# A language-model tower with mixture of experts: one block instead of two, and shared experts of ten groups inside the first stage

## The chip, the cores and the metric

The kernel runs on one core of a Trainium2 chip. The metric is the device time of one execution in microseconds (us), the median of the runs. A core has TensorE (PE; the loading of its weights is shown as PEld), VectorE (DVE), ScalarE (ACT), GpSimd (POOL) and SyncE (SP, here a queue that only starts DMAs). Each takes its instructions in order; they wait for one another by semaphores.

## What is computed

8192 tokens (64 sequences of 128) of width 256 pass through two transformer layers with ReLU feed-forward of width 1024, one gated slot attention, and one mixture of experts. What matters here is the last part:

```
scores = softmax(xf @ router_w);  topk_scores, topk_idx = top_k(scores, 2)
y_e    = (silu(x @ gate_w[e]) * (x @ up_w[e])) @ down_w[e]        # 8 experts, two per token
routed = sum over the token's two experts of score * y_e
shared = (silu(x @ shared_gate_w) * (x @ shared_up_w)) @ shared_down_w   # width 512: two blocks
out    = h + shared + routed
```

with x the layer-normed h.

## The kernel before

**Work and tiles.** A group is two sequences, 256 tokens; there are 32 groups. Every activation is a tile of 128 partitions x 512 f32, cut from one large SBUF tensor, `arena` (66 slots), so nearly every tile has this name in the profile. Products are f16 pairs: a value is split into a high and a low f16 part, and three of the four partial products are added. A product of 256x256 by 256 tokens is 12 matmuls of 256 columns. PSUM has 8 banks of 128x512 f32.

**First stage.** A group passes through layer 0, layer 1, slot attention, and the start of the mixture: norm, router, choice of two experts, rank (its place among the tokens of that expert), and four indirect stores of its rows into `xs_by_expert` (scat). `keep_h` and `keep_x` store h and the f16 pairs of the normed rows to DRAM. These are steps such as `up2.0/P`: name, layer, engine letter (P PE, A ACT, D DVE, G POOL, S SP). `schedule()` (L188) is a list scheduler that runs when the kernel is built: each step has an assumed duration, steps it comes after, and later users that must be gone before its tile is rewritten. It takes again and again the step that can begin first; among those that can begin at the same time it takes the lowest `turn_of`: 16 us per group less the longest path that remains. The result is a fixed order of instructions for every engine, and the PSUM bank of every product. Groups thus overlap, about four at a time, and towards the end they drain.

**Block end.** All this is one `nc.Block()` whose end joins all engines, after SP and POOL have waited for their DMAs (L785, L1213). A second block has the rest.

**Tables.** DVE computes from the counts where each expert's tiles begin (`tables`, L1674 to L1698), which rows and weights each of the 71 tiles of 256 rows gathers, and (`y_rows`, L1702 to L1709, at tile 8) where each token finds its two results.

**Tile stage.** Per tile POOL gathers rows (L1523, twice) and weights (L1515), PE transposes (L1564), ACT and DVE make the high and low parts (L1624, L1713), PE computes gate and up (L1555, 24 matmuls), ACT tanh (L1630), DVE glu and mul (L1718, L1723), ACT high (L1636), DVE low (L1728), PE down (L1605, 12 matmuls), ACT takes the result (L1642), and SP stores it (L1498). In step n PE runs the transposes of n+1, gate and up of n, down of n-1. The weights of the shared experts are loaded at tile 4 (L1495).

**Shared steps.** Then 64 steps of the same form, without transposes, two per group (the two blocks of the shared experts), on the stored pairs (L1484). After a group's second step DVE adds h (`add_shared`, L1735), and one group later `combine` (L1745) adds the two gathered expert rows, each multiplied by its score, in four SCALAR_TENSOR_TENSORs of 128x256. POOL gathers them (L1545, four per group) into two buffers, once the last tile's results are stored. SP stores the output (L1506).

## Time and profile before

| | |
|---|---|
| runs | 2339.23, 2339.39, 2340.0 us, median 2339.39 |
| profiled execution | 2339.8 us, its span 2338.1 us |
| mean granted clock of TensorE | 0.964 |
| PE busy | 2176.6 us, 93% of the span |
| DVE busy | 1783.2 us, 76% |
| POOL busy | 1499.7 us, 64% |
| ACT busy | 1321.0 us, 56% |
| shares of PE in the chain that ended last | L1555 7%, L1605 4% |

Times in all rows are from the start of the span. Busy is the time in which an engine had an instruction; the granted clock is TensorE's, 1.00 being 2.4 GHz and 0.50 being 1.2 GHz. A square bracket behind a row gives the idle time of the engine just before it and what ended it.

### The profile page before, as it was taken

What the parts mean: (1) busy time and instruction counts of PE and PEld (TensorE: products, weight loads), DVE (VectorE), ACT (ScalarE), POOL (GpSimd) and SP (SyncE); (2) the same over time, 40 slices, a digit from 0 to 9 for tenths busy, and PEclk for the clock granted to TensorE, in tenths of its full rate; (3) what the DMA queues carried; (4) which work ended last, traced back from release to release, by engine and by line L of the source; (5) the groups of instructions that cost most, each with busy time, mean ns of one, the idle gap of its engine ahead of it and who ended that gap; (6) DMA issues with size and microseconds to landing.
All of it is one profiled execution on the core that took longest, in us unless ns stands there. A gap on an engine that the chain in (4) does not pass through costs nothing. (4 is left out here: it accounts for less than half of the span.)

```text
span 2338.1 us, 52020 instructions
## 1 busy us (share of the span) xinstructions
PE 2176.6 (93%) x19045; PEld 1919.6 (82%) x19045; DVE 1783.2 (76%) x4281; ACT 1321.0 (56%) x2963; POOL 1499.7 (64%) x1349
## 2 busy tenths in 40 slices
PE   3389999999999999999999999999829999999998
PEld 2278888888888888888888888888618888998887
DVE  3456778888888888888888888889736666667777
ACT  3456666667666676666666667666404545543222
POOL 0288867777777777777777776764326666644444
PEclk8599999999999999999999999999759999999999
DMA  5800011221112211122211221122326557345554
GB/s 174 301 13 8 10 51 60 70 95 69 64 60 71 101 61 64 60 73 92 68 64 60 71 100 58 60 94 79 137 95 222 182 167 248 121 109 168 171 160 148
DMA packets 132986, 238.46 MB, mean 102 GB/s; under 512 B 22528, under 2 KB 63424, under 8 KB 132736
## 3 DMA queue, kind: packets, MB, share of 16 engines
q1 hardware_dynamic: 95856, 152.62, 18.8%
q0 software_dynamic: 32400, 81.06, 11.7%
q8 instruction: 155, 2.54, 0.5%
q10 hardware_dynamic: 4480, 1.46, 0.3%
q14 instruction: 95, 0.78, 0.1%
HBM read 134.92 MB, written 135.53 MB: 116 GB/s over the span
## 5 line engine op out<-in xcount | busy, mean ns | idle before, releaser
L1052 ACT ACTIVATE arena<-bank,bupc 128x256 f32<-128x256 f32 (+1 forms) x1024 | 392.4, 490 | 166.5 <-PE bank L793 164.9
L1555 PE MATMUL bank<-arena 128*128 128x256 f16 x3240 | 377.9, 273 | 0.0
L883 PE MATMUL bank<-Wdn,arena 128*128 128x256 f16 x3072 | 368.8, 273 | 1.5 <-DVE arena L1362 1.1
L793 PE MATMUL bank<-arena,Wup 128*128 128x256 f16 x3072 | 362.8, 273 | 3.8 <-DVE arena L1263 3.8
L1159 POOL TENSOR_TENSOR arena<-arena,gb 128x512 f32<-128x512 f32 x256 | 352.2, 1376 | 13.1
L1555 PEld LDWEIGHTS bank<-arena 128*128 128x128 f16 x3240 | 318.1, 98 | 37.0
L793 PEld LDWEIGHTS bank<-arena,Wup 128*128 128x128 f16 x3072 | 300.3, 99 | 39.3 <-DVE arena L1263 3.3
L883 PEld LDWEIGHTS bank<-Wdn,arena 128*128 128x128 f16 x3072 | 299.2, 99 | 38.9 <-issue 1.5
L1154 POOL TENSOR_SCALAR arena<-arena,mv_o,rstd_o 128x256 f32<-128x256 f32 x128 | 183.3, 1436 | 206.8 <-issue 197.4
L1008 ACT ACTIVATE arena<-bank 128x512 f32<-128x512 f32 (+2 forms) x352 | 196.8, 562 | 104.9 <-PE bank L793 58.4
L1301 DVE TENSOR_TENSOR arena<-arena 128x512 f16<-128x512 f32 x256 | 190.2, 751 | 55.1 <-ACT arena L1052 53.6
L1636 ACT ACTIVATE arena<-arena 128x512 f16<-128x512 f32 x135 | 85.1, 630 | 258.5 <-DVE arena L1723 258.5
L1545 POOL DMA_INDIRECT arena<-y_by_slot,yidx x128 | 122.2, 955 | 145.3 <-DVE arena L1745 94.5
L1605 PE MATMUL bank<-arena 128*128 128x256 f16 x1620 | 200.3, 274 | 4.8 <-DVE arena L1728 4.8
L821 PE MATMUL bank<-ident,arena 128*128 128x128 f32 x1152 | 164.8, 279 | 35.9 <-DVE arena L1269 18.0
L1209 POOL DMA_INDIRECT xs_by_expert<-arena,cur x128 | 133.1, 1040 | 83.2 <-issue 60.4
L1154 POOL TENSOR_SCALAR arena<-arena,mv_m,rstd_m 128x256 f32<-128x256 f32 x128 | 175.8, 1384 | 5.6 <-PE bank L984 2.8
L1605 PEld LDWEIGHTS bank<-arena 128*128 128x128 f16 x1620 | 157.8, 98 | 25.5 <-DVE arena L1728 5.6
L1523 POOL DMA_INDIRECT arena<-xs_by_expert,ridx x142 | 135.0, 951 | 62.1 <-issue 42.4
L821 PEld LDWEIGHTS bank<-ident,arena 128*128 128x128 f32 x1152 | 136.0, 144 | 47.2 <-DVE arena L1269 19.2
L1728 DVE TENSOR_TENSOR arena<-arena 128x512 f16<-128x512 f32 x135 | 93.5, 692 | 94.0 <-ACT arena L1636 94.0
L952 PE MATMUL bank<-arena 128*128 128x64 f32 x1024 | 126.8, 279 | 4.7 <-DVE arena L1362 3.0
(206 smaller groups left out, 4375.9 us busy)
## 6 DMA issues: line engine op xcount, KB each, us to landing
xs_by_expert<-zero SPq DMA_DIRECT2D x32, 2048.0 KB, 7.9
y_by_slot<-arena SPq DMA_DIRECT2D x71, 256.0 KB, 2.3
h_rows<-arena SPq DMA_DIRECT2D x32, 256.0 KB, 2.2
x_pairs<-arena SPq DMA_DIRECT2D x32, 256.0 KB, 2.0
arena<-x_pairs SPq DMA_DIRECT2D x32, 256.0 KB, 2.9
arena<-h_rows SPq DMA_DIRECT2D x32, 256.0 KB, 3.7
out<-arena SPq DMA_DIRECT2D x32, 256.0 KB, 2.2
expert_weights<-arena SPq DMA_DIRECT2D x10, 768.0 KB, 5.2
```

The source lines that it names most:

```text
L793: i = pe.matmul(dst, lhs, rhs, start=(n == 0), stop=(n == len(pairs) - 1))
L821: i = pe.transpose(ps(g, name)[:, k * GT + j * P:k * GT + (j + 1) * P], src[:, j, k * P:(k + 1) * P], ident[:])
L883: i = pe.matmul(ps(g, n)[:, j * D:(j + 1) * D], xa[:, k, j * P:(j + 1) * P], wa[:, k], start=q + j + k + p == 0, stop=q == 3 and j == G - ...
L1008: act.activation(dst, ps(g, name)[:] if src is None else src, ACT.Copy, **kw).then_inc(free[BANK[name, g]], 1)
L1052: i = act.activation(dst[:, m], ps(g, n)[:, m * GT:(m + 1) * GT], ACT.Relu, scale=IWS, bias=bupc[:, l, 2 * q + m:2 * q + m + 1])
L1154: i = pool.tensor_scalar(dst[:, j], src[:, j], mv[:, j, 0:1], rstd[:, j:j + 1], ALU.subtract, ALU.mult)
L1159: pool.tensor_tensor(dst, dst, gb[:, l, n:n + 1].to_broadcast([P, G, D]), op).then_inc(sem, 1)
L1209: pool.indirect_dma_start(xs, bass.IndirectOffsetOnAxis(cur4[:, k:k + 1], 0), XN[:, j], None).then_inc(xs_stored, 16)
L1301: dve.tensor_tensor(flat(AP[l][(4 * g + q) % NAP][:, 1]), flat(RT[l][q % 2]), flat(AP[l][(4 * g + q) % NAP][:, 0]), ALU.subtract).then_inc ...
L1523: pool.indirect_dma_start(XR[i % NXR][:, j], None, xs, bass.IndirectOffsetOnAxis(ridx[:, i, j:j + 1], 0)).then_inc(xr_ready[i % NXR], 16)
L1555: i = pe.matmul(dst, lhs, rhs, start=(n == 0), stop=(n == len(pairs) - 1))
L1605: i = pe.matmul(bank[6 + use % 2][:, j * D:(j + 1) * D], h[:, c, k, j * P:(j + 1) * P], w[:, 2, a, k], start=opens and q == 0, stop=shuts ...
```

## The change

1. **One block.** The block end between the stages is gone. The code of the later stages is the same, wrapped in functions that each engine calls when it has issued its first-stage order. What the block's end ensured is now waited for one by one: POOL waits for the scattered rows, h and pairs before the first gather; PE waits until the banks' last users are done.
2. **Early groups.** For the first ten groups (`NEARLY = 10`) the shared experts are computed as steps of the first stage's order. `ews/S` loads the shared weights, and may start only after the last group's o1 of layer 0, since its tiles lie where layer 0's were; SP also waits there for that step. Per group: `eload/S` (pairs and h), `eg`, `eu`, `ed` on PE, `et`, `eh` on ACT, `el`, `em`, `ew`, `ey` on DVE, and `estore/S`, which stores h plus shared to DRAM. Their turn is 10000 plus the group: they are taken only where nothing else can begin as early.
3. **Tables as steps.** Three steps `tab0`, `tab1`, `tab2` on DVE after the last rank; `y_rows` is the third.
4. **Last stage.** 44 shared steps for 22 groups. The 32 groups are joined with their gathered rows in an order that mixes early and late groups (`PLACES`, `JOIN`): early, late, late, early, and so on; some steps without an add have a join of their own. An early group's sum is loaded from DRAM by SP. ACT multiplies the gathered rows by their scores (`weigh`, four ACTIVATEs of 128x256 per group, ahead of `high` in the step), and DVE adds them in two TENSOR_TENSORs of 128x512, linked. There are three gather buffers instead of two, four for the sums instead of three.
5. **Rank products in f16.** `member`, `strict` and `ones` are f16.
6. Several semaphores are merged; `affine` on POOL becomes `scale` and `shift_` with the same instructions.

```diff
+NEARLY = 10
+def early_rows():
+    rows = [("ews/S", 6.0, [], []),
+            ("eload/S", 3.0, ["keep_x/S", "keep_h/S", "ews/S"], [("eu1/P", 3), ("estore/S", 3)])]
+    for b in range(2):
+        rows += [(f"eg{b}/P", 1.35, ["eload/S"], []),
+                 (f"eu{b}/P", 1.35, [f"eg{b}/P"], []),
+                 (f"et{b}/A", .65, [f"eg{b}/P"], [(f"el{b}/D", 1)]),
+                 (f"el{b}/D", .72, [f"et{b}/A"], [(f"eh{b}/A", 1), (f"ew{b}/D", 1)]),
+                 (f"em{b}/D", .72, [f"el{b}/D", f"eu{b}/P"], []),
+                 (f"eh{b}/A", .65, [f"em{b}/D"], [(f"ed{b}/P", 1)]),
+                 (f"ew{b}/D", .72, [f"eh{b}/A"], []),
+                 (f"ed{b}/P", 1.35, [f"ew{b}/D"] + ([f"ed0/P"] if b else []), [])]
+    rows += [("ey/D", .72, ["ed1/P"], []), ("estore/S", 2.5, ["ey/D"], [])]
+    return rows + [(f"tab{n}/D", 4.0, [f"tab{n - 1}/D"] if n else [], []) for n in range(3)]
+ONCE = {"gp/A": ("stage/D",), "B0/D": ("stage/D",), "B1/D": ("stage/D",), "ews/S": ("o1.0/G",), "tab0/D": ("rank/D",)}
...
     def turn_of(at, g):
-        return 4.0 * g - 120.0 if at[:5] == "stage" else PACE * g - rest[at]
+        if at[:5] == "stage":
+            return 4.0 * g - 120.0
+        return 1e4 + g if at[0] == "e" and "." not in at else PACE * g - rest[at]
...
-        member = sb("member", [P, G, NE])
+        member = sb("member", [P, G, NE], F16)
-        strict = sb("strict", [P, P])
-        ones = sb("ones", [P, P])
+        strict = sb("strict", [P, P], F16)
+        ones = sb("ones", [P, P], F16)
...
+        NLATE = NG - NEARLY
+        NS = NT + NSH * NLATE
+        PLACES = [n for u in range(NLATE) for n in (([u // 2] if u % 2 == 0 and u // 2 < NEARLY else []) + [NEARLY + u])]
+        PLACE = {g: n for n, g in enumerate(PLACES)}
+        JOIN, joined = {}, 0
+        for n in range(NT + 3, NS + 1):
+            if joined < PLACE[NEARLY + (n - 3 - NT) // NSH]:
+                JOIN[n] = [joined]
+                joined += 1
+        JOIN[NS + 1] = list(range(joined, NG))
...
+            def weigh(n):
+                act.wait_ge(yg_ready[n % NYG], 16 * G * 2 * (n // NYG + 1))
+                for j in range(G):
+                    for c in range(2):
+                        k = (PLACES[n] * G + j) * 2 + c
+                        y = YG[n % NYG][:, j, c]
+                        i = act.activation(y, y, ACT.Copy, scale=GATE[:, k:k + 1])
+                i.then_inc(yg_scaled, 1)
...
+                a = ACC[n % NAC]
+                link(dve.tensor_tensor(a, a, YG[n % NYG][:, :, 0], ALU.add))
+                dve.tensor_tensor(a, a, YG[n % NYG][:, :, 1], ALU.add).then_inc(comb_done, 1)
...
+                    elif at == "ews/S":
+                        sp.wait_ge(out_step[0], NG)
+                        for n in range(NSH):
+                            sp.dma_start(WS_[:, n].rearrange("p w a k d -> p (w a k d)"),
+                                         wtab[(NE + n) * P:(NE + n + 1) * P, :]).then_inc(ws_ready, 16)
+                    elif at == "eload/S":
+                        sp.wait_ge(xp_stored, 16 * (g + 1))
+                        sp.wait_ge(ho_stored, 16 * (g + 1))
+                        if g >= NHB:
+                            sp.wait_ge(*filled(g - NHB, "eu1"))
+                            sp.wait_ge(es_stored, 16 * (g - NHB + 1))
...
+                    elif at == "estore/S":
+                        sp.wait_ge(*taken(g, "ey"))
+                        sp.dma_start(ad[g], flat(HB[g % NHB])).then_inc(es_stored, 16)
+                later_stages_sp(sp)
```

## Rows read from the trace of the kernel before

**Rows 1.** Table of stretches: us, then busy us and records of each engine.
```profile
core 0: us, PE busy (x) PEld busy (x) DVE busy (x) ACT busy (x) POOL busy (x), PEclk, DMA share, GB/s
1556.00:1640.00 84.00, 81.07 (x709) 68.83 (x707) 77.17 (x213) 54.00 (x122) 49.03 (x46) 1.00 0.27 94
1640.00:1720.00 80.00, 56.01 (x336) 46.66 (x336) 54.84 (x177) 27.49 (x58) 21.45 (x24) 0.66 0.32 114
1720.00:1754.20 34.20, 1.99 (x8) 1.56 (x9) 10.38 (x31) 0.60 (x1) 11.12 (x12) 0.50 0.33 107
...
1760.00:2070.00 310.00, 302.96 (x2753) 271.47 (x2751) 194.77 (x284) 158.55 (x276) 195.74 (x201) 1.00 0.58 179
2070.00:2328.00 258.00, 255.96 (x2342) 227.82 (x2340) 198.19 (x347) 78.70 (x134) 120.11 (x126) 1.00 0.51 157
```

**Rows 2.** Timeline around the block's end: start, us, engine, line.
```profile
1719.94 0.17 DVE L1446 CAST cur<-rank 128x4 int32<-128x4 f32 x1
...
1734.24 0.17 DVE L1674 SCALAR_TENSOR_TENSOR cnt<-iota,base 128x8 f32<-128x8 f32 x1 [13.99 <-PEq L750]
...
1744.39 0.20 DVE L1698 CAST widx<-wrow 128x72 int32<-128x72 f32 x1
...
1748.95 1.12 PE L1564 MATMUL bank<-ident,arena 128*128 128x128 f32 x4 [29.90 <-DMA arena<-xs_by_expert,ridx]
...
1754.23 4.90 PE L1555 MATMUL bank<-arena 128*128 128x256 f16 x24
```

**Rows 3.** Chain that ended last, in order of time: start, us, what.
```profile
1759.57 2.62 PE bank L1555 x24
```

**Rows 4.** Timeline of DVE in the shared steps, add to add.
```profile
2307.62 0.69 DVE L1735 SCALAR_TENSOR_TENSOR arena<-bank,arena 128x512 f32<-128x512 f32 x1
...
2308.22 1.79 DVE L1745 SCALAR_TENSOR_TENSOR arena<-arena,GATE 128x256 f32<-128x256 f32 x4
...
2309.93 0.68 DVE L1718 SCALAR_TENSOR_TENSOR arena<-arena,bank 128x512 f32<-128x512 f32 x1
...
2315.50 0.69 DVE L1735 SCALAR_TENSOR_TENSOR arena<-bank,arena 128x512 f32<-128x512 f32 x1
```

**Rows 5.** Line L1728: durations in ns (min/median/max), first and last start.
```profile
L1728 DVE TENSOR_TENSOR arena<-arena x135: 691/692/707, 1760.6 to 2327.9; 128x512 f16<-128x512 f32 x135
```

**Rows 6.** Timeline of POOL: the last group's o1 of layer 0.
```profile
1553.62 2.73 POOL L1154 TENSOR_SCALAR arena<-arena,mv_o,rstd_o 128x256 f32<-128x256 f32 x2 [6.93 <-issue]
```

**Rows 7.** Timeline of the tile stage: waits of PE, and y_rows on DVE.
```profile
1786.63 0.66 PE L1564 MATMUL bank<-ident,arena 128*128 128x128 f32 x4 [1.29 <-DMA arena<-xs_by_expert,ridx]
...
1793.52 0.22 DVE L1702 TENSOR_SCALAR yidx<-SIDX 128x128 int32<-128x128 int32 x1
...
1798.22 0.29 DVE L1709 TENSOR_TENSOR yidx<-SIDX,arena 128x128 int32<-128x128 int32 x1
...
1801.35 0.83 PE L1605 MATMUL bank<-arena 128*128 128x256 f16 x6 [2.11 <-DVE arena L1728]
```

**Rows 8.** Line L1110: an ACTIVATE of 128x256 from SBUF.
```profile
L1110 ACT ACTIVATE arena<-arena x64: 400/464/468, 307.6 to 1700.2; 128x256 f32<-128x256 f32 x64
```

**Rows 9.** Timeline of the first shared steps.
```profile
2086.27 1.36 POOL L1545 DMA_INDIRECT arena<-y_by_slot,yidx  x1 [0.30 <-issue]
...
2088.36 1.47 PE L1605 MATMUL bank<-arena 128*128 128x256 f16 x12
```

**Rows 10.** Line L1545, the gathers: durations, waits (us, times), landing.
```profile
L1545 POOL DMA_INDIRECT arena<-y_by_slot,yidx x128: 940/946/1454, 2081.6 to 2329.8; - x128
...
  DVE arena L1745: 94.5, 30
...
DMA to landing us min/median/max: 2.7/3.5/4.7
```

**Rows 11.** Line L1376: a TENSOR_TENSOR of 128x512 f32 within SBUF.
```profile
L1376 DVE TENSOR_TENSOR arena<-arena x32: 675/682/1346, 275.2 to 1686.4; 128x512 f32<-128x512 f32 x32
```

**Rows 12.** Timeline of PE, saturated: the rank products and what follows.
```profile
1039.18 0.29 PE L983 MATMUL bank<-member,strict 128*128 128x16 f32 x2
...
1039.55 1.47 PE L883 MATMUL bank<-Wdn,arena 128*128 128x256 f16 x12
```

More of the change, by code:

```diff
@@ L168 @@
 OPENS |= {f"{n}/P": [n] for n in ("gx", "q", "k", "fv0", "fv1", "st", "gz", "gp", "o", "ot", "w", "mx")}
+OPENS |= {f"{n}{b}/P": [f"{n}{b}"] for b in range(2) for n in ("eg", "eu")} | {"ed0/P": ["ey"]}
 SHUTS = {f"{n}.{l}/A": f"{n}.{l}" for l in range(2) for n in ("x", "t", "v", "pt", "up0", "up1", "up2", "up3")}
@@ L188, in way @@
         if at not in rest:
-            rest[at] = us[at] + max((way(f) + HOP[at[-1]] for f in follow[at]), default=0.0)
+            rest[at] = us[at] + max((way(f) + HOP[at[-1]] for f in follow[at] if f != "eload/S"), default=0.0)
         return rest[at]
@@ L201, in begin @@
         for n in after[at]:
-            if (n, g) not in end:
+            c = min(g, groups[n] - 1)
+            if (n, c) not in end:
                 return None
-            t = max(t, end[n, g] + HOP[n[-1]])
+            t = max(t, end[n, c] + HOP[n[-1]])
         for n, c in gone[at]:
@@ L209, in begin @@
                 t = max(t, end[n, g - c] + HOP[n[-1]])
-        if g == 0 and at in ("gp/A", "B0/D", "B1/D"):
-            if ("stage/D", groups["stage/D"] - 1) not in end:
+        if g == 0 and at in ONCE:
+            n, c = ONCE[at][0], groups[ONCE[at][0]] - 1
+            if (n, c) not in end:
                 return None
-            t = max(t, end["stage/D", groups["stage/D"] - 1] + HOP["D"])
+            t = max(t, end[n, c] + HOP[n[-1]])
         need = len(OPENS.get(at, ()))
@@ L504, in build @@
         dve_step = sem("dve_step")
+        pool_step = sem("pool_step")
+        ex_ready = [sem(f"early_rows_loaded{n}") for n in range(NHB)]
+        et_ready = sem("early_tanh_ready")
+        eh_ready = sem("early_high_ready")
+        el_ready = sem("early_low_ready")
+        es_stored = sem("early_rows_stored")
+        ed_half = sem("early_down_half_done")
         ws_ready = sem("shared_weights_ready")
@@ L550, in att_dst @@
             return Wao[:, a, k]
+        steps = [0]
         cols = [(nwc[:, 0], norm_w), (nwc[:, 1], gnorm_w)]
@@ new lines, in later_stages_dve, with link, x_low, glu @@
+        def later_stages_dve(dve):
+            def link(ins):
+                steps[0] += 1
+                ins.then_inc(dve_step, 1)
+                dve.wait_ge(dve_step, steps[0])
+            def x_low(i):
+                dve.wait_ge(xh_ready, i + 1)
+                dve.tensor_tensor(XT[i % 2][:, 1].rearrange("p k t -> p (k t)"), bank[i % 2][:],
+                                  XT[i % 2][:, 0].rearrange("p k t -> p (k t)"), ALU.subtract).then_inc(xl_ready, 1)
+            def glu(n):
+                dve.wait_ge(me_ready, n + 1)
+                dve.scalar_tensor_tensor(MA[n % 2], ME[n % 2], 1.0, bank[2 + n % 2][:], ALU.add, ALU.mult).then_inc(glu_done, 1)
+            def mul(n):
+                dve.wait_ge(u_full, n + 1)
+                dve.wait_ge(glu_done, n + 1)
+                dve.scalar_tensor_tensor(MA[n % 2], bank[4 + n % 2][:], 0.5 * IWS * IWS, MA[n % 2], ALU.mult,
+                                         ALU.mult).then_inc(mul_done, 1)
+            def low(n):
+                dve.wait_ge(mh_ready, n + 1)
+                dve.tensor_tensor(flat(MP[n % 2][:, 1]), MA[n % 2], flat(MP[n % 2][:, 0]), ALU.subtract).then_inc(ml_ready, 1)
+            def add_shared(u):
+                n = PLACE[NEARLY + u]
+                dve.wait_ge(down_done, NT + NSH * (u + 1))
+                dve.wait_ge(hb_ready[u % NHB], 16 * (u // NHB + 1))
+                if n >= NAC:
+                    dve.wait_ge(out_stored[n % NAC], 16 * (n // NAC))
+                dve.scalar_tensor_tensor(flat(ACC[n % NAC]), bank[6 + (NT + u) % 2][:], IWS, flat(HB[u % NHB]), ALU.mult,
+                                         ALU.add).then_inc(acc_done, 1)
+            def combine(n):
+                g = PLACES[n]
+                if g < NEARLY:
+                    dve.wait_ge(ae_ready, 16 * (g + 1))
+                else:
+                    dve.wait_ge(acc_done, g - NEARLY + 1)
+                dve.wait_ge(yg_scaled, n + 1)
+                a = ACC[n % NAC]
+                link(dve.tensor_tensor(a, a, YG[n % NYG][:, :, 0], ALU.add))
+                dve.tensor_tensor(a, a, YG[n % NYG][:, :, 1], ALU.add).then_inc(comb_done, 1)
+            x_low(0)
+            for n in range(NS + 1):
+                if n >= 1:
+                    low(n - 1)
+                if n + 1 < NT:
+                    x_low(n + 1)
+                u, b = divmod(n - 2 - NT, NSH)
+                if n - 2 >= NT and b == NSH - 1:
+                    add_shared(u)
+                for k in JOIN.get(n, ()):
+                    combine(k)
+                if n < NS:
+                    glu(n)
+                    mul(n)
+            add_shared(NLATE - 1)
+            for k in JOIN[NS + 1]:
+                combine(k)
```

696 lines of the change are left out of this document (367 added, 329 removed).

## The prediction

> **What bounds the kernel now.** I read the table of stretches first: mean granted clock, busy time of each engine, records of PE [rows 1]. Three things are to be seen. In 1556 to 1640 us PE is busy 81.1 of 84 us: the first stage is bound by TensorE. In 1640 to 1720 it is busy 56.0 of 80 us at a mean granted clock of 0.66, and in 1720 to 1754 only 2.0 of 34 us at 0.50: the first stage drains, its last groups being chains of short steps, and then nothing is left for PE. From 1760 on it is busy again: 303.0 of 310 us in the expert tiles, 256.0 of 258 in the shared steps.
>
> The order of time around the gap [rows 2] says what fills the 34 us: the last rank leaves DVE at 1719.94, the table arithmetic starts at 1734.24 behind the block's end, lasts to 1744.59, then come row gathers, the first transposes (1748.95), and the first products at 1754.23 at half clock: 24 in 4.90 us, against 2.62 for the next 24 from 1759.57 [rows 3].
>
> So a PE hole of a good 110 us lies ahead of work that PE does later at its bound: a shared group costs 7.88 us at the end of the kernel (add to add two steps on, 2307.62 to 2315.50 [rows 4]), and ten cost 78.8 us.
>
> **How big the hole is.** Saturated, a record of PE takes 81.07/709 = 0.114 us [rows 1]. The 336 records of 1640 to 1720 and the 8 after them are 39 us of work at full clock, in 114.2 us. That leaves 75 us, 2.9 us before 1640 and 2.3 us from the half-clock products: 80 us, for 78.8 us of early work. On PE it would just fit. But each early group also needs seven DVE operations of 0.69 us (el, em, ew twice, and ey; they are the operations of L1718, L1723, L1728 and L1735 [rows 5]): 4.8 us, 48 us for ten, plus the 4.9 us of y_rows, which moves there. DVE's idle time is 84 - 77.2 = 6.8, 80 - 54.8 = 25.2 and 34.2 - 10.4 = 23.8 us [rows 1]: 56 us for 53. Both engines would have to be filled almost wholly, by steps that form chains of six hops, in an order fixed beforehand. I don't expect that.
>
> **The change, part by part.** The sum is of the profiled execution, span 2338.1 us; its time is 2339.8, 1.7 above, and the median of the runs is 2339.39.
>
> 1. *Ten groups leave the last stage*: -78.8 us [rows 4].
>
> 2. *What they cost in the drain.* They can't begin before the last group's o1 of the first layer, which starts at 1553.62 and takes 2.73 us [rows 6], and the loads of the two shared experts and of the first rows; say 1565. From there to the last rank DVE has some 30 us idle. The early steps have the lowest rank, and these pauses are short, so I take two thirds: 20 us, four groups. The last rank itself I leave at 1720. Against it: an early step can't be broken off, so a late group's step finds up to 1.31 us (PE) or 0.69 us (DVE) ahead of it; half of that for some 16 PE steps, and less often for some 25 of DVE, is 10 us or so. For it: PE's records took 56.0 us where 38.4 would do at full clock, 17.6 us too long, about half on the last group's chain, and with filled gaps the clock stays up. I set these equal; each alone would move the end by 8 to 10 us. Then six groups remain at 1720: 6 x 7.88 = 47.3 us. They cover the tables (15 us of DVE with y_rows), the scatter's landing and the row gathers, which end before 1750 even if slowed. The tables are chains of linked operations that stand in DVE's queue in lumps (10.4 us in two, 4.9 in one), while PE is two steps of 1.31 us ahead: 4 us lost. End of early work 1771.3. Then PE goes through transposes, ACT and DVE before its first product (four records, then one operation of at most 0.7 us on each, and hops: 2.5 us), 2.62 us of product and 0.44 of transposes: second products at 1776.9 where they now start at 1759.57: +17.3 us. Cover gone: with no group done by 1720 this is +48.8, with six done +1.6.
>
> 3. *Tile stage.* y_rows (1793.52 to 1798.5) stalls PE 2.11 us at 1801.35; the shared experts' load stands ahead of a row gather that PE waits 1.29 us for [rows 7]. Both move away: -3.4 us (between 0 and -4.5). The other memory waits of the tiles stay.
>
> 4. *First join.* ScalarE weighs the gathered rows with four ACTIVATEs of 128x256. The same shape takes 0.40 to 0.46 us [rows 8], so 1.7 us, placed ahead of high of the step. The first is due two steps earlier than the first combine now. Group 0's last gather is issued at 2086.27 [rows 9] and lands 3.5 us later [rows 10], 2089.8; weigh to 2091.5, then high and low with hops, 1.4: PE's down products come at 2092.9 where they now come at 2088.36 [rows 9]. +4.5 us, once (0 to 7: later steps may take part of it).
>
> 5. *Later joins.* Now the shared stage is a tie between PE (72 products, 7.87 us) and the loop of DVE and ACT (low, add, combine, glu, mul, high), 7.88 us. A combine takes 1.71 us of it (2308.22 to 2309.93) [rows 4]. The new one is two TENSOR_TENSORs of 128x512, 0.68 us each [rows 11] and a link: 1.4. But there are 32 joins for 22 groups: per four steps three joins (4.2 us) where there were two (3.4 us): +0.8 us, in ten such rounds 8 us, less 1.5 us that PE is ahead at first: +6.5. Ends: 0, if the slack of the other steps takes it, and +10, if weigh, 1.7 us ahead of high, delays that too. The last two combines are shorter by 0.3 us each: -0.6.
>
> 6. *Rank products in 16 bit.* strict, ones and member become f16. Now the two products are four records in 0.37 us (1039.18 to 1039.55) [rows 12], since f32 gives two each. At one each, two records of 0.09 us go: 0.18 us per group, on PE at its bound, 31 times: -5.6 us (0 to -8).
>
> 7. *At nothing.* Ten loads of pairs and rows, ten stores and ten loads of sums: the DMA share is 0.32 in the drain and 0.33 behind it [rows 1], and SP waits there anyway. SP waits on each ey with nothing urgent behind it but the stores of later groups; without that cover it would cost a store's landing per group, some 2 to 3.5 us. Merged semaphores, the split of affine, the arena's layout: the same instructions.
>
> Span: 2338.1 - 78.8 + 17.3 - 3.4 + 4.5 + 6.5 - 0.6 - 5.6 = 2278.0, and with 1.7 around it, less 0.4 from profiled run to median, **2279 us**.
>
> **Rivals.** *(A) The hole is filled wholly*, six groups done by 1720: part 2 is +1.6: 2264 us. For it: PE's and DVE's idle time both just suffice, the clock comes back. Against: chains and fixed order. *(B) The early work comes late*: hardly one group is done by 1720, because the planner's order gives DVE, 91% busy in 1556 to 1640, to the late groups, or because the early steps push the last rank out as far as they fill. Then +45: 2307 us. In this case the change does half of what it says: the steps hide only the tables. *(C) Gathers slower than their joins.* POOL needs 4 x 1.25 us per group, 160 us for 32, in a stage of now 173 + 11 us. One gather took 1.45 us instead of 0.95 [rows 10]; if each of the two adds of a join did that to one, 6.0 us per group, 192 us: +8: 2288 us. The Trainium skill, GPSIMD Engine Reference, section 8 (Key points), says that GpSimd shares its SBUF interfaces with VectorE and contends with DVE instructions that have two SBUF inputs, as the new adds do; by that rule this is the case to expect. The trace speaks against a large effect: the median is 0.95 us [rows 10] although every step has a two-input L1728 [rows 5]. *(D) Slower than before*: joins wait for gathers one by one, as now, where POOL sits 94.5 us for combines [rows 10] and a group takes 7.88 us whatever PE does. With 32 groups after the last tile that is 252 us against my 184: +68: 2347 us. It needs a round trip of 3 buffers that takes over 3 x 7.7 us; issue, landing, weigh and combine sum up to 5 + 3.5 + 1.7 + 1.4 = 11.6 us, so it is unlikely.
>
> **How the numbers follow.** Forecast 0.47, A 0.24, B 0.20, C 0.05, D 0.04. The range takes in A with part 5 at its lower end (2257) and B (2307). It leaves out D and the tails of A and B. A measurement of this kernel tells a change of 0.2%, 4.7 us, from none. All but D are faster by more than that; between them little lies: faster 0.95, same 0.01, slower 0.04.
>
> **What would show it.** In the table of stretches: PE near full and granted clock 1.00 from 1640 to the first tile; first tile's products at about 1772 (A: 1757, B: over 1795). Of the ten ey, four before the last rank. The last rank between 1712 and 1730. In the tiles no pause at the second weight round. ACT waiting some 6 us ahead of the first weigh, and then pairs of shared steps of 7.9 and 8.6 us in turn; POOL's wait for combines falls from 94.5 us to under 30. Rank: two records in 0.2 us. I would be wrong if PE's queue stood still behind an early product that waits for DVE, with PE's idle time in the drain as large as now; or if the last rank came later by more than 20 us.

## The result and the profile after

| | before | after |
|---|---|---|
| median of four runs | 2339.31 us | 2284.99 us |
| all runs | 2336.58 to 2340.00 | 2280.73 to 2285.98 |
| ratio, with its 95% interval | | 0.9766 (0.9749 to 0.9783) |
| profiled execution, its span | 2339.8, 2338.1 | 2284.49, 2282.4 |
| mean granted clock of TensorE | 0.964 | 0.984 |

The kernel became 54.3 us faster. The forecast of 2279 us was 6 us too low; the range of 2257 to 2307 held the time. The table of stretches of the kernel after, columns as in [rows 1]:

```profile
1556.00:1640.00 84.00, 80.30 (x701) 68.00 (x700) 74.82 (x204) 52.77 (x113) 46.45 (x44) 1.00 0.32 116
1640.00:1720.00 80.00, 75.46 (x677) 65.47 (x678) 69.83 (x185) 36.07 (x73) 18.00 (x19) 0.98 0.40 138
1720.00:1760.00 40.00, 27.73 (x211) 22.22 (x209) 29.52 (x76) 6.98 (x12) 13.82 (x13) 0.86 0.47 155
...
1780.00:2090.00 310.00, 306.77 (x2796) 275.74 (x2794) 192.36 (x280) 160.62 (x278) 193.17 (x199) 1.00 0.56 178
2090.00:2262.00 172.00, 161.89 (x1469) 142.38 (x1468) 128.47 (x198) 95.62 (x199) 126.03 (x121) 1.00 0.67 206
```

In 1640 to 1720 PE has 677 records where [rows 1] had 336, and the granted clock is 0.98 where it was 0.66. The hole that is left lies behind 1720: 27.7 of 40 us busy at 0.86. The last stage, 161.9 of 172 us, is a little less full than before (256.0 of 258).

The timeline of PE from the last rank products to the first products of the tile stage (start, us, what, and in brackets the idle time before it and what ended it):

```profile
1723.68 0.17 PE L1374 MATMUL bank<-member,strict 128*128 128x16 f16 x1
1723.71 0.17 PE L1375 MATMUL bank<-member,ones 128*128 128x16 f16 x1
1723.73 6.71 PE L1184 MATMUL bank<-arena 128*128 128x256 f16 x60
1732.48 4.09 PE L1184 MATMUL bank<-arena 128*128 128x256 f16 x36 [2.04 <-issue]
1737.56 1.49 PE L1395 MATMUL bank<-arena 128*128 128x256 f16 x12 [0.98 <-DVE arena L1915]
1743.12 2.74 PE L1395 MATMUL bank<-arena 128*128 128x256 f16 x12 [4.08 <-DVE arena L1915]
...
1756.47 2.72 PE L1184 MATMUL bank<-arena 128*128 128x256 f16 x12 [5.17 <-issue]
...
1768.86 2.79 PE L1395 MATMUL bank<-arena 128*128 128x256 f16 x24 [1.45 <-DVE arena L1915]
1772.44 1.09 PE L900 MATMUL bank<-ident,arena 128*128 128x128 f32 x8 [0.78 <-DVE arena L1918]
1774.51 1.70 PE L891 MATMUL bank<-arena 128*128 128x256 f16 x14 [0.97 <-DVE arena L1013]
```

L1184 and L1395 are early gate and up, and early down. PE pauses seven times in these rows, 15.5 us in all, and behind the two longest pauses 12 matmuls take 2.7 us, where 1.47 us is their time at full clock. From the last rank products to the last early product (1771.65) it is 47.9 us, in which PE does 252 of the 720 records of the early groups, 28.7 us of work at 0.114 us each; the other 19 us are five of the pauses (13.7 us) and the low clock. Of the ten `ey` (L1918), the first at 1672.22, five lie ahead of the last rank (L1889) and the sixth just behind it. Timeline of DVE there, with `y_rows` (L1114 to L1121) and the low part of an early step (L1915) behind it:

```profile
1716.29 0.68 DVE L1918 SCALAR_TENSOR_TENSOR arena<-bank,arena 128x512 f32<-128x512 f32 x1
...
1724.78 0.17 DVE L1889 CAST cur<-rank 128x4 int32<-128x4 f32 x1
...
1725.12 0.69 DVE L1918 SCALAR_TENSOR_TENSOR arena<-bank,arena 128x512 f32<-128x512 f32 x1
...
1737.42 0.22 DVE L1114 TENSOR_SCALAR yidx<-SIDX 128x128 int32<-128x128 int32 x1
...
1742.17 0.29 DVE L1121 TENSOR_TENSOR yidx<-SIDX,arena 128x128 int32<-128x128 int32 x1
1742.38 0.68 DVE L1915 TENSOR_TENSOR arena<-arena 128x512 f16<-128x512 f32 x1
```

PE's pause of 4.08 us, up to 1743.12, ends behind this last row. Two pauses, of 2.04 and 5.17 us, have no releaser in the profile; SP's queue shows their cause. The timeline of SP behind the last rank, issues of DMAs:

```profile
1746.62 0.32 SPq L1176 DMA_DIRECT2D h_with_shared<-arena  x1
1750.85 0.32 SPq L1172 DMA_DIRECT2D arena<-x_pairs  x1
1751.21 0.43 SPq L1173 DMA_DIRECT2D arena<-h_rows  x1
```

The load of a group's pairs (L1172) starts 4.23 us after the store of a sum (L1176), since it waits until the store three groups back has landed (`es_stored`). The early gate product waits for the pairs and for h (L1173) on one semaphore, and h landed 5.17 us after its issue:

```profile
L1173 SPq DMA_DIRECT2D arena<-h_rows x1: 430/430/430, 1751.2 to 1751.2; - x1
...
DMA to landing us min/median/max: 5.2/5.2/5.2
```

That is 1756.38, and PE's products begin at 1756.47: here is the pause of 5.17 us. The one of 2.04 us ends in the same way, with the h loaded at 1728.85, which landed at 1732.39, 0.09 us ahead of PE.

What the span gained, by the landmarks of the two profiles:

| stretch | before | after | difference |
|---|---|---|---|
| start to the first rank | 361.0 | 360.1 | -0.9 |
| to the last group's o1 of layer 0 | 1192.6 | 1184.8 | -7.8 |
| to the last rank | 166.3 | 179.9 | +13.6 |
| to the second products of the tile stage | 39.6 | 52.8 | +13.2 |
| to ACT's take of the last tile's result | 318.6 | 314.0 | -4.5 |
| to the last down product | 250.5 | 183.3 | -67.2 |
| to the end | 9.5 | 7.5 | -2.0 |

The sum is -55.6 us, with rounding, of 55.7.

### The profile page after: what moved, and what is told of

It is laid out like the page before. It is cut to its first block and busy times, and to the rows that moved or that the text cites. A ratio compares the mean times of both kernels' runs of the same rounds, so it can differ in the third digit from the quotient of the medians.

```text
span 2282.4 us, 52030 instructions
## 1 busy us (share of the span) xinstructions
PE 2152.0 (94%) x18981; PEld 1894.2 (83%) x18981; DVE 1765.2 (77%) x4217; ACT 1371.3 (60%) x3091; POOL 1506.6 (66%) x1349
## 5 line engine op out<-in xcount | busy, mean ns | idle before, releaser
L1184 PE MATMUL bank<-arena,Wup 128*128 128x256 f16 x3072 | 363.0, 273 | 3.8 <-DVE arena L1706 3.8
L1184 PEld LDWEIGHTS bank<-arena,Wup 128*128 128x128 f16 x3072 | 300.0, 98 | 39.2 <-DVE arena L1706 3.1
L891 PE MATMUL bank<-arena 128*128 128x256 f16 x2760 | 320.3, 273 | 7.6 <-DMA arena<-x_pairs 6.5
L891 PEld LDWEIGHTS bank<-arena 128*128 128x128 f16 x2760 | 269.0, 98 | 40.8 <-DMA arena<-x_pairs 9.1
L1744 DVE TENSOR_TENSOR arena<-arena 128x512 f16<-128x512 f32 x256 | 185.5, 733 | 49.9 <-ACT arena L1472 48.3
L1654 POOL DMA_INDIRECT xs_by_expert<-arena,cur x128 | 127.5, 996 | 95.0 <-issue 66.7
L1212 PE MATMUL bank<-ident,arena 128*128 128x128 f32 x1152 | 161.9, 276 | 25.7 <-DVE arena L1712 18.3
L941 PE MATMUL bank<-arena 128*128 128x256 f16 x1380 | 169.6, 273 | 5.9 <-DVE arena L1028 5.9
L882 POOL DMA_INDIRECT arena<-y_by_slot,yidx x128 | 134.1, 1048 | 61.4 <-issue 38.7
L975 ACT ACTIVATE arena<-arena 128x512 f16<-128x512 f32 x115 | 72.5, 630 | 168.8 <-DVE arena L1023 168.4
L941 PEld LDWEIGHTS bank<-arena 128*128 128x128 f16 x1380 | 134.5, 98 | 22.6 <-DVE arena L1028 6.7
L1028 DVE TENSOR_TENSOR arena<-arena 128x512 f16<-128x512 f32 x115 | 79.6, 692 | 85.2 <-ACT arena L975 85.2
## 6 DMA issues: line engine op xcount, KB each, us to landing
y_by_slot<-arena SPq DMA_DIRECT2D x71, 256.0 KB, 2.3
h_rows<-arena SPq DMA_DIRECT2D x32, 256.0 KB, 2.1
x_pairs<-arena SPq DMA_DIRECT2D x32, 256.0 KB, 2.0
arena<-x_pairs SPq DMA_DIRECT2D x32, 256.0 KB, 4.7
arena<-h_rows SPq DMA_DIRECT2D x32, 256.0 KB, 5.0
out<-arena SPq DMA_DIRECT2D x32, 256.0 KB, 2.8
```

The costliest lines, as they stand in the source:

```text
L891: i = pe.matmul(dst, lhs, rhs, start=(n == 0), stop=(n == len(pairs) - 1))
L941: i = pe.matmul(bank[6 + use % 2][:, j * D:(j + 1) * D], h[:, c, k, j * P:(j + 1) * P], w[:, 2, a, k], start=opens and q == 0, stop=shuts ...
L1184: i = pe.matmul(dst, lhs, rhs, start=(n == 0), stop=(n == len(pairs) - 1))
L1212: i = pe.transpose(ps(g, name)[:, k * GT + j * P:k * GT + (j + 1) * P], src[:, j, k * P:(k + 1) * P], ident[:])
L1744: dve.tensor_tensor(flat(AP[l][(4 * g + q) % NAP][:, 1]), flat(RT[l][q % 2]), flat(AP[l][(4 * g + q) % NAP][:, 0]), ALU.subtract).then_inc ...
```

## The experiments

All are edits of the kernel after, and each computes the whole result. The theory at this point: the hole takes in five groups ahead of the last rank; the early steps push that rank out by some 14 us; behind it, work and waits (the store-to-load round trip, DVE's lump of `y_rows`) go by turns; and the last stage pays one late join and then its DVE and ACT loop. The rivals: most of the gain is due to the block end and the 16-bit rank rather than to the early groups; the drain costs the same wherever the early steps stand; the last stage is limited by something else. The runs of one kernel spread by 2 to 9 us (rank in 32 bit by 14, the kernel before by 7 to 11), so that less than 3 us between two medians says nothing by itself. The kernel before ran beside them in three sets, with medians of 2342.93 (rank in 32 bit, no, five and late early groups), 2340.28 and 2339.01 us; differences between kernels are given in medians, and taken by the ratios they would shift by up to 3 us. The profiled executions differ by up to 5.5 us already at the first rank (356.7 to 362.2 us); so intervals between landmarks are compared.

**Rank in 32 bit.** The rank products back in f32 (point 5 of the change, part 6 of the prediction).

```diff
-        member = sb("member", [P, G, NE], F16)
+        member = sb("member", [P, G, NE])
-        strict = sb("strict", [P, P], F16)
-        ones = sb("ones", [P, P], F16)
+        strict = sb("strict", [P, P])
+        ones = sb("ones", [P, P])
```

> The changed kernel with member, strict and ones back in f32. Theory: the rank products were worth more than the 5.6 us of the prediction; the last group's o1 of layer 0 came 8.7 us earlier after the change (1544.90 against 1553.62), and this is all of it. So that o1 goes back to 1553 +-1 and the time to about 2293 us, 8 us above the changed kernel. Rival: the 8.7 us come from the merged semaphores or the start-up, then o1 stays at 1545 and the time at 2285.

Measured: 2292.23 us, ratio to before 0.9808 (0.9768 to 0.9849), 7.2 above the kernel after. Its timeline of PE at the last rank:

```profile
1730.43 0.29 PE L1374 MATMUL bank<-member,strict 128*128 128x16 f32 x2
1730.57 0.37 PE L1375 MATMUL bank<-member,ones 128*128 128x16 f32 x2
1730.79 3.44 PE L1184 MATMUL bank<-arena 128*128 128x256 f16 x30
```

0.36 us from the first to the next work, against 0.05 in the rows of after. From the first rank to the last group's o1 it takes 1193.0 us, as before (1192.6), and the kernel after 1184.8: 8 us over 31 groups, 0.26 each. The term is real and was put 2 us too low.

**No early groups.** The one block alone.

```diff
-NEARLY = 10
+NEARLY = 0
...
-            sp.wait_ge(es_stored, 16 * NEARLY)
-            sp.wait_ge(*filled(NEARLY - 1, "eu1"))
```

> The changed kernel with no early group (NEARLY = 0): one block, tables as steps, all 32 groups in the last stage with the new joins, 64 shared steps. Theory: without early steps the last rank is not pushed: o1 of the last group at 1545, rank 166 us later, at 1711; the tables then start at once instead of 14 us later, so that the first products come some 21 us after the rank, at 1732 (before: 1754). The time is 2317 us: 22 us below before, 32 above the change. Rival: if pushing is not by the early steps, the rank stays at 1725 and the time is 2331.

Measured: 2313.64 us, 0.9884 (0.9857 to 0.9911). So of the 54.3 us about half, 25.7 us, comes without any early group (the 8 us of the rank among it), and 28.7 us from the ten. The rank is at 1708.5, 166.5 us after o1, as before (166.3). Its timeline of PE:

```profile
1707.33 0.18 PE L1373 MATMUL bank<-member,ones 128*128 128x16 f16 x1
1725.23 1.09 PE L898 MATMUL bank<-ident,arena 128*128 128x128 f32 x4 [17.72 <-DMA arena<-xs_by_expert,ridx]
1732.61 1.08 PE L898 MATMUL bank<-ident,arena 128*128 128x128 f32 x4 [6.29 <-DMA arena<-xs_by_expert,ridx]
1733.48 4.40 PE L889 MATMUL bank<-arena 128*128 128x256 f16 x24
...
1738.15 2.78 PE L889 MATMUL bank<-arena 128*128 128x256 f16 x24
```

Without the block end the way from the last rank to the second products is 29.7 us instead of 39.6. By landmarks, this profiled execution is 26.4 us shorter than that of the kernel before: 9.9 on this way, 7.4 up to the last group's o1 (the rank), 3.0 from the second products to the last down product, 2.0 at the end, and 4.3 ahead of the first rank, where it is chance.

**Five early groups.**

```diff
-NEARLY = 10
+NEARLY = 5
```

> The changed kernel with five early groups instead of ten. Theory: all five are done by the last rank, which comes at 1721 to 1725; PE then has nothing to do beside the tables, first products 21 us after the rank, at 1744, 30 us earlier than with ten, and 5 x 7.87 = 39 us more in the last stage: 2294 us. Rival: if the late groups are pushed by the number of early steps that stand in the order and not by those of before the rank, the rank comes earlier than 1721 and the time nears 2285.

Measured: 2295.08 us, 0.9799 (0.9773 to 0.9826). The first five groups bring 18.6 us (3.7 each), the next five 10.1 (2.0 each), each for 7.88 us of PE work [rows 4]. The last rank is at 1722.66, and PE is idle 17.7 and 6.3 us for the first gathered rows, as without early groups. So the second five fill that pause, and the first five push the rank already (175.7 us after o1).

**Early steps behind the last rank.** The same ten groups, barred from all of the drain.

```diff
-ONCE = {..., "ews/S": ("o1.0/G",), ...}
+ONCE = {..., "ews/S": ("rank/D",), ...}
```

> The changed kernel with the load of the shared weights, and so all early steps, only after the last rank. Theory: last rank at 1711, then ten groups one after the other, 79 us plus some 10 for table lumps and load round trips: second products at 1805 instead of 1777.6, time 2313 us. Rival: if early steps inside the drain only push the drain out as far as they fill it (they gain nothing there), this kernel is as fast as the changed one, 2285.

Measured: 2316.68 us, 0.989 (0.9864 to 0.9917), 3 us over the kernel with no early groups. The rank is at 1712.1, 165.6 us after o1, and the second products at 1810.6. This is rival B built outright (2307 in the prediction; it comes out 10 above that). Behind the last rank ten early groups are worth nothing on net; begun in the drain, 28.7 us. The table of stretches of this kernel, where PE has 326 records in the drain at a clock of 0.63:

```profile
1640.00:1720.00 80.00, 54.70 (x326) 44.69 (x325) 56.11 (x187) 23.50 (x52) 21.27 (x23) 0.63 0.39 142
```

**A planner that protects the late groups.** It takes an early step only if no other step could begin before its end.

```diff
+            can = [c for c in can if turn_of(c[2], todo[c[2]]) < 1e4 or not any(
+                turn_of(o, todo[o]) < 1e4 and u < c[0] + us[c[2]] for u, _, o in can)]
```

> The changed kernel, but the planner takes an early step only where no step of the other kind on the same engine could begin before its end. Theory: the five early groups ahead of the last rank push it out by 13 us since they can't be broken off; now nearly none is there, the rank comes 168 us after the last o1 of layer 0 (before 166, changed 180), nine groups are left for behind it, and the time is 2308 us. Rival: an early step ahead of the rank costs as much as it saves, then 2285.

Measured: 2306.27 us, 0.9858 (0.9835 to 0.988). The last rank comes at 1710.5, 164.8 us after o1: the push is gone, 15 us. But the second products come at 1797.2, 20 us later than in the kernel after. The stretch of the drain:

```profile
1640.00:1720.00 80.00, 62.93 (x502) 53.33 (x501) 65.23 (x206) 28.56 (x60) 23.02 (x23) 0.89 0.32 113
```

175 records fewer than after, or 20 us at 0.114. To push the rank was the right bargain: what the gaps take in is worth more than the rank's delay.

**Loads of pairs and h apart.** Only the pairs' buffer has to be free when the pairs are loaded; only h has to wait for the store. `ehold/S` is a step of its own, and `ey` waits for it.

```diff
-            ("eload/S", 3.0, ["keep_x/S", "keep_h/S", "ews/S"], [("eu1/P", 3), ("estore/S", 3)])]
+            ("eload/S", 2.0, ["keep_x/S", "ews/S"], [("eu1/P", 3)]),
+            ("ehold/S", 2.0, ["keep_h/S", "eload/S"], [("estore/S", 3)])]
...
```

> The changed kernel with eload split: the load of the pairs waits only for the products three groups back, the load of h, a step of its own, for the store of the sum. Theory: PE's waits of 5.2 and 2.0 us ahead of an early gate product (1756.47, 1732.48) are the round trip store, landing, load, and go; with the half clock they bring, 7 to 8 us: 2277 us. Rival: DVE's table lumps and the chain of the early steps are late at the same place, so the time stays within 2 us of 2285.

Measured: 2273.83 us, 0.9723 (0.9705 to 0.9741), 11.2 below the kernel after; the intervals don't touch. The second products come at 1767.56 instead of 1777.57, though the last rank is at 1730.5. Its timeline of PE behind it:

```profile
1730.73 10.64 PE L1187 MATMUL bank<-arena 128*128 128x256 f16 x96
1743.58 2.72 PE L1187 MATMUL bank<-arena 128*128 128x256 f16 x12 [2.21 <-DVE arena L1914]
1750.35 5.70 PE L1398 MATMUL bank<-arena 128*128 128x256 f16 x36 [4.05 <-DVE arena L1910]
```

No pause without a releaser is left (two of 2.04 and 5.17 us before); 96 matmuls run in one piece. What remains are waits for early operations of DVE that stand behind its lumps, the tables (L1914) and `y_rows` (L1910). Seven of the 11.2 us are these two pauses. The split also changes the planner's order: 192 of the 720 early records are left behind the last rank instead of 252, and the rank itself comes 184.3 us after o1 instead of 179.9. How much of the other four is due to this order, and how much to the clock and to products that no longer wait for h, was not separated.

**`y_rows` back at tile 8.**

```diff
-    return rows + [(f"tab{n}/D", 4.0, [f"tab{n - 1}/D"] if n else [], []) for n in range(3)]
+    return rows + [(f"tab{n}/D", 4.0, [f"tab{n - 1}/D"] if n else [], []) for n in range(2)]
```

with the call of `tables(dve, 2)` at step 8 and the threshold of `tab_ready`.

> The changed kernel with y_rows back at tile 8 of the tile stage. Theory: its 4.9 us on DVE cost PE 4.1 us in the drain (wait at 1743.12) and some 2 us of half clock, but 2.1 us at tile 8: 2281 us. Rival (the prediction's part 3: hidden in the drain): 2.1 us dearer, 2287 us.

Measured: 2281.61 us, 0.9755 (0.9736 to 0.9773), 3.4 below the kernel after, at the edge of what is told. The second products come at 1771.70, 5.9 sooner. The 5 us of `y_rows` in the drain (1737.42 to 1742.46) cost PE the 4.08 us ahead of 1743.12; at tile 8 they cost 2.11 before [rows 7]. From the second products to the last down product it now takes 499.9 us instead of 497.3. So part 3's gain in the tiles was given back in the drain, with a little more.

**Pairs loaded one place sooner in the last stage.** In the kernel after SP issues a load of pairs behind the output store of the join before it.

```diff
+            ahead = 0
             for n, g in enumerate(PLACES):
                 u = g - NEARLY
+                while ahead + NHB < NLATE and PLACE[NEARLY + ahead] <= n + 1:
+                    sp.wait_ge(u_full, NT + NSH * (ahead + 1))
+                    load_x(ahead + NHB)
+                    ahead += 1
                 if u >= 0 and u + NHB < NLATE:
-                    sp.wait_ge(u_full, NT + NSH * (u + 1))
-                    load_x(u + NHB)
```

> The changed kernel with one place more of lead for SP's loads of pairs in the last stage: they no longer stand behind the combine and the store of the place before. Theory: the last stage's loss beyond the first join is 6.5 us of PE's waits for x_pairs, not the loop of DVE and ACT that the prediction had; these go, 2279 us. Rival (the prediction's part 5): the loop of DVE and ACT is as slow as the pairs are late, PE then waits for DVE instead, 2285 us.

Measured: 2285.16 us, 0.9776 (0.9756 to 0.9795), no gain: the rival holds. (Its profiled execution, 2280.16 us, is its fastest. Of the 4.3 us by which its span is below that of the kernel after, 3.3 lie ahead of the first rank, and from the second products to the end it gains nothing: 505.2 us against 504.8.) The waits of PE behind the first join, first in the kernel after:

```profile
PE bank L891 <- DMA arena<-x_pairs: 6.5, 8, 1.9
PE bank L941 <- DVE arena L1028: 0.7, 1, 0.7
```

and in this kernel (L944 is down, L1031 low):

```profile
PE bank L944 <- DVE arena L1031: 4.8, 8, 2.1
PE bank L894 <- DMA arena<-x_pairs: 0.6, 1, 0.6
```

The loads' wait went, and one for DVE came in its place. Two of its rounds in PE's timeline:

```profile
2196.64 1.48 PE L944 MATMUL bank<-arena 128*128 128x256 f16 x12 [0.42 <-DVE arena L1031]
...
2212.95 1.48 PE L944 MATMUL bank<-arena 128*128 128x256 f16 x12 [0.41 <-DVE arena L1031]
```

A round of four steps takes 16.31 us where PE's work is two of 7.87, 15.74: 0.57 over, in the prediction's part 5 +0.8. The two kinds of wait together fell only from 7.2 to 5.4 us. DVE's timeline in it shows the loop: every idle time is 0.70 us, ahead of low, for ACT's high, and there are three pairs of adds in four steps:

```profile
2199.28 0.69 DVE L1039 SCALAR_TENSOR_TENSOR arena<-bank,arena 128x512 f32<-128x512 f32 x1
2199.88 0.68 DVE L1050 TENSOR_TENSOR arena<-arena 128x512 f32<-128x512 f32 x1
2200.60 0.69 DVE L1051 TENSOR_TENSOR arena<-arena 128x512 f32<-128x512 f32 x1
2201.21 0.68 DVE L1021 SCALAR_TENSOR_TENSOR arena<-arena,bank 128x512 f32<-128x512 f32 x1
2201.99 0.69 DVE L1026 SCALAR_TENSOR_TENSOR arena<-bank,arena 128x512 f32<-128x512 f32 x1
2203.38 0.69 DVE L1031 TENSOR_TENSOR arena<-arena 128x512 f16<-128x512 f32 x1 [0.70 <-ACT arena L978]
```

**The same, and the combine behind glu and mul on DVE.**

```diff
-                for k in JOIN.get(n, ()):
-                    combine(k)
                 if n < NS:
...
                     mul(n)
+                for k in JOIN.get(n, ()):
+                    combine(k)
```

> The kernel of r7 (pairs loaded sooner) with combine put behind glu and mul of its step on DVE. In r7 the last stage runs in rounds of four steps of 16.31 us, with one wait of PE for DVE of 0.42 us in each, where PE's work is 15.74 us. Theory: this is the loop of low, add, combine, glu, mul and high; with combine beside high it is gone, rounds are 15.75 us, and the time is about 6 us below r7, 7 to 8 below the changed kernel: 2277 us. Rival: DVE or POOL is short of throughput there, rounds stay at 16.3, 2283 us.

Measured: 2279.14 us, 0.9746 (0.9717 to 0.9775). That is 5.9 below the kernel after and nearer to 2277 than to 2283, but the intervals overlap, and from the second products to the last down product the profiled execution takes 494.5 us instead of 497.3, only 2.8 less. PE's waits behind the first join:

```profile
PE bank L894 <- DMA arena<-x_pairs: 2.6, 3, 1.3
PE bank L944 <- DVE arena L1031: 2.0, 2, 1.5
```

4.6 us instead of 7.2: the loop is shorter, and some of the waits for loads are back.

**First join one step later.**

```diff
-        for n in range(NT + 3, NS + 1):
+        for n in range(NT + 4, NS + 1):
```

> The changed kernel with the first join one step later. Theory: PE's 4.1 us of waits behind the first weigh shrink to under 1 us, 2281 us. Rival: gathers set the pace from there on and the wait comes back at the next join, 2285 us.

Measured: 2282.01 us, 0.976 (0.9739 to 0.9782). At the first joins PE waits 0.92 and 0.61 us instead of 3.49 and 0.65. From the second products to the last down product it takes 496.0 us where the kernel after takes 497.3; the difference in the medians, 3.0, is within the spread.

**What helps, together:** the split load, `y_rows` at tile 8, pairs sooner, combine behind mul, and on ACT the weighing behind tanh.

> The changed kernel with the split loads (r5), y_rows at tile 8 (r6), the pairs sooner (r7), combine behind mul (r9), and weigh behind tanh, so that a late gather doesn't hold high of the step. Theory: the waits are apart from one another and the gains add: 11 for the split, 3 for y_rows, 7 for the last stage, 3 for the first join: 2262 us. Rival: what is taken out of the drain is filled by the next wait there (early products behind early DVE steps), 2268 us or more.

Measured: 2263.75 us, 0.9676 (0.9654 to 0.9698), 21.2 below the kernel after and the fastest of all. The single gains over the kernel after sum up to 20.5 (11.2, 3.4, 5.9). The profiled execution was the fastest of its four, 4.2 us below their median. Its stretches:

```profile
1640.00:1720.00 80.00, 76.74 (x706) 67.65 (x707) 69.32 (x184) 35.45 (x72) 16.80 (x18) 1.00 0.44 146
1720.00:1760.00 40.00, 34.76 (x314) 30.18 (x313) 33.07 (x82) 11.86 (x22) 18.32 (x18) 1.00 0.50 166
```

34.8 of 40 us at a clock of 1.00 behind 1720, where the kernel after had 27.7 at 0.86. It comes to the time of the prediction's rival A (2264, the first tile's products at 1757; here 1754.2), though not wholly in its way. The second products come at 1757.29, 20.3 us sooner than in the kernel after, though the last rank is at 1727.3; but from the last o1 to them it takes 213.8 us, 7.9 more than before, where A had 1.6 more. The rest came in the stages behind: 491.3 us from the second products to the last down product, where the kernel after takes 497.3.

**The same with eleven early groups.**

```diff
-NEARLY = 10
+NEARLY = 11
```

> The kernel of r10 with eleven early groups instead of ten. Theory: behind the last rank an early group costs what it saves in the last stage, 7.87 us, once the row gathers have landed; with the waits gone there is no gain and no loss over r10, within 2 us. Rival: the drain still has holes that an eleventh group fills, 4 us below r10.

Measured: 2269.57 us, 0.9693 (0.9668 to 0.9717): 5.8 slower than with ten, where at most 2 either way was expected, a miss. Its second products come at 1767.61, 10.3 us later than with ten (2.7 of it already at the first rank); what the group saves at the end is 7.88. Its stretch from 1720 to 1770 is nearly full, 46.8 us busy, so a further group finds no hole: the way from the last rank to the second products is 37.1 us instead of 30.0. And the end does not give the group's 7.88 us back. PE's part there shrinks by 3.7 us (487.6 against 491.3 from the second products to the last down product), but from that product to the end it takes 16.1 us instead of 9.3. Three joins are left behind the last step, where there were two, and ACT waits for their gathers:

```profile
L886 POOL DMA_INDIRECT arena<-y_by_slot,yidx x128: 942/949/1431, 2090.3 to 2261.7; - x128
...
2265.42 1.70 ACT L993 ACTIVATE arena<-arena,GATE 128x256 f32<-128x256 f32 x4 [4.66 <-DMA arena<-y_by_slot,yidx]
```

From the first gather to the last it takes 171 us, with ten early groups 170, and in both POOL hardly waits for a combine (5.2 and 3.1 us). With eleven groups PE is done with the last stage before POOL has issued the last gathers: the gathers set the end now, as in the prediction's rival C, but only from eleven groups on. The size of the loss is less sure: the two profiled executions are the slowest of four here and the fastest of four with ten groups.

## Why the prediction was right, and where it missed

**Right: the mechanism and the largest terms.** The hole of the drain, seen in [rows 1] and [rows 2], was filled by work from the end of the kernel; clock and PE records say so. The ten groups' leaving, first join and later joins (parts 1, 4 and 5) summed up to -67.8 us; the last stage shrank by 67.2. Part 3: -3.4, measured -4.5. Part 6: -5.6, measured -7.8, since the two products of a group went from 0.36 to 0.05 us in the rows, and not from 0.37 to 0.19.

**Missed, part 2: "I set these equal".** The last rank was left at 1720 because the push by the early steps and the gain from the clock were taken to cancel. They don't. From o1 to the last rank it took 13.6 us longer; with early steps barred (165.6) or shy (164.8) it falls back to what it was before (166.3). The push was on the 10 us side of the two, and more; the clock's share for the late groups stays hidden in it. From the last o1 to the second products the kernel after takes 232.7 us where it took 205.9: +26.8, and part 2 had +17.3. So part 2 was 9.5 us too low. The spans missed by only 4.5 because other terms were off the other way: the rank gave 2.2 us more than part 6 had, the tiles 1.1 more than part 3 and the end 1.4 more than forecast, and 0.9 came ahead of the first rank, by chance. The rest of the 6 us is that the median lies 2.6 us above the profiled span, where the forecast had 1.3.

**Luck in part 2: two errors that nearly cancel.** Behind the last rank the prediction had six groups of work, 47.3 us, and 4 us lost, 51.3 in all. The early work did end near there, 46.9 us behind the rank, but it was made up otherwise. By PE's records 252 of 720 were left behind the rank's products, three and a half groups or 28.7 us, and 19 us were lost. Up to the last rank six and a half groups were done on PE (five by their last step, `ey`) and not four, and the time lost behind it was nearly five times what was allowed.

**Missed, part 7: SP's transfers "at nothing".** I priced the landing of a store at 2 to 3.5 us per group if SP's cover were gone, but held that nothing urgent stood behind it. The load of the pairs three groups on stood there. With more than six groups done the cover was gone: 4.23 us from store to load, 5.17 us of PE's time, then half clock. The kernel with the split load is 11.2 us faster.

**Missed in part 2: y_rows hidden by six groups.** The prediction allowed 4 us for all of DVE's lumps; that of `y_rows` alone cost 4.08, and one of the tables 0.98.

**Right in size, wrong in the first cause: part 5.** +6.5 us was forecast for a loop of DVE and ACT. In the kernel after no pause behind the first join is put down to DVE but one of 0.65 and, in the very last step, one of 1.75: PE waits 6.5 us for pairs, in eight places, because SP's queue stands behind the output stores. The loop is beneath it: with the pairs sooner it comes out at 0.57 us a round and takes the whole gain. Moving the combine, which brought waits for both, suggests that the two are about equally near. Part 4's wait was as forecast, 3.49 and 0.65 us of PE against 4.5:

```profile
2102.44 1.70 ACT L989 ACTIVATE arena<-arena,GATE 128x256 f32<-128x256 f32 x4 [5.08 <-DMA arena<-y_by_slot,yidx]
```

**The rivals.** A (the hole filled wholly) failed for the push and for the waits behind the rank; the kernel with all fixes comes to its time, in part by gains elsewhere. B (early work late) is not what happened; its half "the early steps push the last rank out" did, by 13.6 us, but not as far as they fill. D (each join waits for its gathers) and C (gathers slower than joins) did not occur. Line L882, the gathers of the results, in the kernel after:

```profile
L882 POOL DMA_INDIRECT arena<-y_by_slot,yidx x128: 940/946/1443, 2095.0 to 2271.3; - x128
...
  DVE arena L1048: 4.4, 3
```

POOL waits 4.4 us for combines where it was 94.5 [rows 10], so it is closer to setting the pace. The median is still 946 ns, but the mean rose from 955 ns (122.2 us for 128) to 1048 (134.1), with the new adds of two SBUF inputs beside it. The 48 gathers that ran beside such an add took 1161 ns on average, the 48 beside no TENSOR_TENSOR of VectorE 944. The kernel with no early groups has the same adds, but POOL waits for the combines there (85.0 us), only four gathers run beside an add, and its mean is 954 ns. The rule of the Trainium skill, GPSIMD Engine Reference, section 8 (Key points), that GpSimd contends with such VectorE instructions, agrees with this. The size, 0.09 us a gather or 12 us of POOL over 128, did not reach PE in this kernel; with eleven early groups POOL sets the end.

**The signs named beforehand.** Held: the last rank within 1712 to 1730 (1724.8), the first products near 1772 (1774.5, though parts 2 and 6 by themselves add up to 1768), ACT's first wait (5.1 for 6), POOL's wait under 30, the rank's two records, no pause at the second weight round. The rank's place is in part luck: 13.6 us of push against an o1 that came 8.7 us sooner. Not held: clock 1.00 up to the first tile (0.86 from 1720 to 1760), and four `ey` ahead of the last rank (five). Pairs of steps of 7.9 and 8.6 us in turn appeared as rounds of four: 16.77 us on average between PE's waits at 2147.72 and 2265.12, against 16.5.

## What to carry to other kernels

Work moved into a drain is worth what it fills minus how far it pushes the chain that ends the drain; measure both from one landmark, and don't set them equal for want of a number (here 15 us of push bought 20). An end time that comes out as forecast doesn't confirm its terms: count the work that is left and the time lost on it, each by itself. When a moved step has transfers, write down what each transfer waits for and what stands behind it in its queue: a load that needs two buffers waits for the later of them, and splitting it was worth more than any other edit. And when a limit is removed without gain, the next one may lie just beneath it; take both away in one kernel. Before more work is taken out of the last stage, add up what another engine still has to do there (here POOL's gathers, 170 us).

## What the runs showed of the hardware

- One group's two rank products, 128 by 16 columns, hold up PE by 0.36 us in f32 (two records each) and 0.05 us in f16 (one each) when it is saturated; per group the kernel gained 0.26 us.
- What lies ahead of the first rank, almost the same instructions in all kernels, ended anywhere from 356.7 to 362.2 us in fourteen profiles, more than many edits bring.
- In the drain of the kernel after, the ten stores of a sum, 256 KB each, landed 2.0 to 5.0 us after their issue, the load behind a store started within 0.1 us of the landing in six of seven cases, and its h landed 2.9 to 5.2 us after its own issue. From the store at 1746.62 to the first use at 1756.47 it was near 10 us, in which nothing of the profile marks PE's pause but "issue".
- An indirect gather took 1161 ns of POOL on average beside a TENSOR_TENSOR of 128x512 f32 with both inputs in SBUF, and 944 beside none.
- In the drain, filling PE kept its granted clock at 0.98 to 1.00, against 0.63 to 0.66 in the kernels with the hole, and 0.89 in the one with the shy planner. After the pause of 5.17 us, 12 matmuls took 2.72 us, where they take 1.47 at full clock, and so did the next 12 (2.77).
